# ODE attention with the exponentials stationary in P.V, and score units of 2048 and 1024 columns in turn

**Profiler page.** One profiled execution on the slowest core, in us unless ns is written; L12 is line 12 of the kernel. 1 busy time (PEld: TensorE's weight loads), 2 busy tenths in 40 slices (PEclk: granted clock), 3 DMA queues, 4 the chain that ended last, 5 costly groups with the idle time before them and its releaser, 6 DMA issues.

```text
span 9832.0 us, 128797 instructions; the slowest of 8 cores (9813.6 to 9832.0 us)
## 1 busy us (share of the span) xinstructions
PE 7398.0 (75%) x43256; PEld 3257.0 (33%) x43256; DVE 4218.8 (43%) x6329; ACT 5831.9 (59%) x5946; POOL 751.3 (8%) x650
## 2 busy tenths in 40 slices
PE   3229569965995799489939983998499759975997
PEld 2214234432332333233314332333233323322333
DVE  5554733325334433543353335333533453345334
ACT  6632322225884688368827872787288638864885
POOL 0000100001002000400030001000200130012000
PEclk9999779987997899799979996999799879987999
DMA  8741041211001001200020001000100120011004
GB/s 258 250 148 37 5 148 60 95 69 33 20 19 57 27 20 29 85 26 20 26 94 20 20 23 59 20 20 27 59 20 20 45 75 20 19 55 63 20 17 141
DMA packets 257001, 558.18 MB, mean 57 GB/s; under 512 B 87408, under 2 KB 87920, under 8 KB 256368
## 3 DMA queue, kind: packets, MB, share of 16 engines
q1 hardware_dynamic: 256368, 549.93, 17.5%
HBM read 363.20 MB, written 136.31 MB: 51 GB/s over the span
## 4 chain that ended last, share of the span: by engine, by line
PE 68%; DVE 15%; issue 7%; DMA 5%; ACT 4%; SPq 1%; DVEq 0%; POOL 0%; ACTq 0%; POOLq 0%
PE o_pV L1425 22%; PE o_pJ L1347 9%; PE o_pS L1403 7%; PE o_pS L1408 6%; PE o_pS L1474 5%; PE o_pJ L1353 5%; PE f_pS L1026 5%; PE f_pS L1045 2%; DVE o_uu L1807 2%; PE o_pV L1333 2%; ACT o_yq L1493 2%; DVE o_mqk L1624 1%; DVE o_mqk L1626 1%; DVE o_uu L1809 1%; ACT o_pp L1517 1%
## 5 line engine op out<-in xcount | busy, mean ns | idle before, releaser
L1517 ACT ACTIVATE o_pp<-o_pS,o_negc 128x1024 bf16<-128x1024 f32 x4096 | 4459.2, 1134 | 957.9 <-PE o_pS L1410 573.5
L1425 PE MATMUL o_pV<-o_pp,o_vv 128*65 128x512 bf16 x8192 | 2595.6, 399 | 3.8 <-ACT o_pp L1517 3.3
L1347 PE MATMUL o_pJ<-o_hqT,o_wq 128*128 128x512 bf16 x4096 | 1261.6, 381 | 0.0
L1530 ACT ACTIVATE o_hy<-o_uu 128x1024 bf16<-128x1024 f32 x128 | 135.2, 1056 | 1309.3 <-DVE o_uu L1809 1309.3
L1425 PEld LDWEIGHTS o_pV<-o_pp,o_vv 128*65 128x65 bf16 x8192 | 581.0, 110 | 968.8 <-issue 968.8
L1333 PE MATMUL o_pV<-id,o_yq 128*128 128x128 f16 x2048 | 209.1, 266 | 909.0 <-ACT o_yq L1493 895.6
L1403 PE MATMUL o_pS<-o_qs,o_ks 64*128 64x512 bf16 x2048 | 793.2, 388 | 73.0 <-ACT o_pp L1517 57.2
L1408 PE MATMUL o_pS<-o_qx,o_kx 64*128 64x512 bf16 x2048 | 819.6, 400 | 14.2
L1410 PE MATMUL o_pS<-o_qs,o_ks 64*128 64x512 bf16 x2048 | 823.2, 402 | 0.0
L1405 PE MATMUL o_pS<-o_qx,o_kx 64*128 64x512 bf16 x2048 | 797.8, 390 | 0.0
L1667 DVE CAST o_yf<-o_pV 65x512 bf16<-65x512 f32 x512 | 351.3, 686 | 868.1 <-PE o_pV L1425 867.8
(11 more groups left out here) (215 smaller groups left out, 8494.0 us busy)
## 6 DMA issues: line engine op xcount, KB each, us to landing
o_zt<-z_h SPq DMA_DIRECT2D x112, 512.0 KB, 3.5
f_w<-wT SPq DMA_DIRECT2D x48, 1024.0 KB, 7.6
o_wq<-wT SPq DMA_DIRECT2D x192, 256.0 KB, 3.0
acc_h<-o_ac SPq DMA_DIRECT2D x96, 512.0 KB, 2.6
o_ac<-acc_h SPq DMA_DIRECT2D x96, 512.0 KB, 4.7
wT<-p_stg SPq DMA_DIRECT2D x168, 256.0 KB, 2.1
o_qx<-o_qs SPq DMA_DIRECT2D x128, 256.0 KB, 3.8
p_w<-wgate SPq DMA_DIRECT2D x32, 512.0 KB, 10.6
```

Source lines behind the costliest of these rows:

```text
L1347: ins = te.matmul(bank[:], self.wq[b][:, "qk".index(kind), s, :], self.hqT[:, s, c * 512:(c + 1) * 512], start=(s == 0), stop=(s == 7))
L1425: ins = te.matmul(self.pV[m % 2][0:65, :], self.vv[b][:, 2 * r + j, h01 * 65:h01 * 65 + 65], self.pp[u % 4][:, j * 512:(j + 1) * 512], sta ...
L1517: se.activation(out=self.pp[u % 4][:], in_=self.pS[u % 2][:], func=ACT.Exp, scale=0.125, bias=self.negc[b][:, h01:h01 + 1]).then_inc(self. ...
```

**Old kernel.**

- time, median of 3 runs: 9840.25 us (9839.57 to 9842.19)
- the profiled execution: span of its slowest core: 9832.0 us (cores 9813.6 to 9832.0)
- TensorE busy (matmuls): 7398.0 us, 75%
- ScalarE busy: 5831.9 us, 59%
- VectorE busy: 4218.8 us, 43%
- TensorE on the chain that ended last: 68%
- VectorE and ScalarE on that chain: 15% and 4%

**Computes.**

```python
xn = layernorm(x)
h = xn + retention(xn, ...)
for _ in range(2):                       # Runge-Kutta, dt = 1/2: 8 calls of ode_func
    k1 = ode_func(z); k2 = ode_func(z + k1 * (dt / 2))
    k3 = ode_func(z + k2 * (dt / 2)); k4 = ode_func(z + k3 * dt)
    z = z + (k1 + 2 * k2 + 2 * k3 + k4) * (dt / 6.0)
out = x + z * silu(ffn(xn))

def ode_func(z, Wqkv, Wo_o, a_o, b_o):   # B, N, D = 1, 2048, 1024 on one core; 16 heads of 64
    h = dyn_tanh(z, a_o, b_o)
    qkv = bit_linear(h, Wqkv).reshape(B, N, 3, 16, 64)
    q, k, v = (qkv[:, :, 0], qkv[:, :, 1], qkv[:, :, 2])
    attn = softmax(einsum('bnhd,bmhd->bhnm', q, k) * scale, axis=-1)
    out = einsum('bhnm,bmhd->bnhd', attn, v).reshape(B, N, D)
    return bit_linear(out, Wo_o)
```

**Patch.** The exponentials become the stationary operand of P.V: per key tile and 512 queries four matmuls, each with 128 x 128 exponentials as weights and 65 columns of V streaming, and the output comes out with queries on the partitions. The copy and the transposes back fall away. The score units hold four and two key tiles in turn (PSUM tiles of four banks and two banks, one exponential for a whole unit); P.V and the projections get one bank each (in part c the first head pair uses both in turn). The projection steps of a pair are shared out so that units of two tiles take four times as many as units of four. The maxima of q and k are reduced in chunks of 512 columns as the chunks are made.

```diff
-        self.vv = [sb(f"vv{i}", [128, NT, 130], BF16) for i in range(2)]
-        self.pp = [sb(f"pp{i}", [128, 1024], BF16) for i in range(4)]
+        self.vv = [sb(f"vv{i}", [128, NT, 132], BF16) for i in range(2)]
+        self.pp = [sb(f"pp{i}", [128, (2048, 1024)[i % 2]], BF16) for i in range(4)]
...
-        self.pS = [E(nc.psum_tensor(f"o_pS{i}", [128, 1024], F32)) for i in range(2)]
-        self.pV = [E(nc.psum_tensor(f"o_pV{i}", [128, 512], F32)) for i in range(2)]
-        self.pJ = [E(nc.psum_tensor(f"o_pJ{i}", [128, 512], F32)) for i in range(2)]
+        self.pA = E(nc.psum_tensor("o_pA", [128, 2048], F32))
+        self.pB = E(nc.psum_tensor("o_pB", [128, 1024], F32))
+        self.pV = E(nc.psum_tensor("o_pV", [128, 512], F32))
+        self.pJ = E(nc.psum_tensor("o_pJ", [128, 512], F32))
+        self.pS = [self.pA]
...
+        self.units, self.first, self.ends = [], [], {}
+        for h in range(HO):
+            self.first.append(len(self.units))
+            p = 0
+            while p < 64:
+                k = min(64 - p, (4, 2)[len(self.units) % 2])
+                self.units.append((h, p, k))
+                if (p + k) // 16 > p // 16:
+                    self.ends[len(self.units) - 1] = 4 * h + (p + k) // 16 - 1
+                p += k
...
+    def half_b(self, i):
+        return self.pB[:, (i % 2) * 512:(i % 2 + 1) * 512]
+
+    def bank(self, hp, g):
+
+        return self.pV if hp == 0 and g % 2 else self.pJ
...
         hp, b = L % HP, L % 2
-        gg = 13 * L + self.gpos(hp, kind, c)
-        bank = self.pJ[gg % 2]
+        g = self.gpos(hp, kind, c)
+        gg = 13 * L + g
+        bank = self.bank(hp, g)
         if s == 0:
-            if gg >= 2:
-                te.wait_ge(self.pjf, gg - 1)
+            if hp == 0 and g >= 1:
+                if g >= 2:
+                    te.wait_ge(self.pjf, gg - 1)
+            elif gg >= 1:
+                te.wait_ge(self.pjf, gg)
             te.wait_ge(self.wl[b], 48 * (L // 2 + 1))
...
-    def pe_qk(self, te, st, n):
-        u = st * 512 + n
-        hp, r0 = divmod(n, 64)
-        h01, r1 = divmod(r0, 32)
-        ncc, r = divmod(r1, 8)
+    def scores(self, u):
+        return self.pB if u % 2 else self.pA
+
+    def pe_s(self, te, st, u):
+
+        h, p0, k = self.units[u]
+        hp, h01 = divmod(h, 2)
         L, b = st * HP + hp, (st * HP + hp) % 2
-        if r0 == 0:
+        if u == self.first[h] and h01 == 0:
             te.wait_ge(self.dup[b], 64 * (L // 2 + 1))
-        q = slice(ncc * 512, (ncc + 1) * 512)
-        ev, od = 2 * r * 128, (2 * r + 1) * 128
-        x = r * 128
         lo, hi = slice(0, 64), slice(64, 128)
-        if h01 == 0:
-            te.matmul(self.pS[u % 2][:, 0:512], self.ks[b][lo, ev:ev + 128], self.qs[b][lo, q],
-                      start=True, stop=True)
-            te.matmul(self.pS[u % 2][:, 512:1024], self.kx[b][hi, x:x + 128], self.qx[b][hi, q],
-                      start=True, stop=True).then_inc(self.s_rdy)
-        else:
-            te.matmul(self.pS[u % 2][:, 0:512], self.kx[b][lo, x:x + 128], self.qx[b][lo, q],
-                      start=True, stop=True)
-            te.matmul(self.pS[u % 2][:, 512:1024], self.ks[b][hi, od:od + 128], self.qs[b][hi, q],
-                      start=True, stop=True).then_inc(self.s_rdy)
-
-    def pe_av(self, te, st, n):
-        u = st * 512 + n
-        hp, r0 = divmod(n, 64)
-        h01, r1 = divmod(r0, 32)
-        r = r1 % 8
-        m = u // 8
+        for j in range(0, k, 2):
+            ncc, kt = divmod(p0 + j, 16)
+            q = slice(ncc * 512, (ncc + 1) * 512)
+            ev, od = slice(kt * 128, (kt + 1) * 128), slice((kt + 1) * 128, (kt + 2) * 128)
+            x = slice(kt * 64, kt * 64 + 128)
+            k0, q0, k1, q1 = ((self.ks, self.qs, self.kx, self.qx) if h01 == 0 else
+                              (self.kx, self.qx, self.ks, self.qs))
+            ins = te.matmul(self.scores(u)[:, j * 512:(j + 1) * 512],
+                            k0[b][lo, ev if h01 == 0 else x], q0[b][lo, q], start=True, stop=True)
+            if j == 0 and u >= 2:
+                ins._wait_ge(self.p_rdy, st * self.nU + u - 1)
+            ins = te.matmul(self.scores(u)[:, (j + 1) * 512:(j + 2) * 512],
+                            k1[b][hi, x if h01 == 0 else od], q1[b][hi, q], start=True, stop=True)
+        ins.then_inc(self.s_rdy)
+
+    def pe_av(self, te, st, u):
+
+        h, p0, k = self.units[u]
+        hp, h01 = divmod(h, 2)
         L, b = st * HP + hp, (st * HP + hp) % 2
-        if r0 == 0:
+        if u == self.first[h] and h01 == 0:
             te.wait_ge(self.pjf, 13 * L + 12)
-        if r == 0 and m >= 2:
-            te.wait_ge(self.yn_s, m - 1)
-        for j in range(2):
-            ins = te.matmul(self.pV[m % 2][0:65, :], self.vv[b][:, 2 * r + j, h01 * 65:h01 * 65 + 65],
-                            self.pp[u % 4][:, j * 512:(j + 1) * 512],
-                            start=(r == 0 and j == 0), stop=(r == 7 and j == 1))
-        ins.then_inc(self.av)
-
-    def pe_yt(self, te, m):
-        te.wait_ge(self.yf_s, m + 1)
-        pt = self.pV[m % 2][:].bitcast(BF16)
-        for j in range(4):
-            ins = te.transpose(pt[:, j * 128:j * 128 + 65],
-                               self.yf[m % 2][0:65, j * 128:(j + 1) * 128],
-                               self.bld.midn[0:65, 0:65])
-        ins.then_inc(self.yt_s)
-
-    @staticmethod
-    def steps(i):
-
-        return range(min(96, i * 8 // 5), min(96, (i + 1) * 8 // 5))
+        for j in range(k):
+            ncc, kt = divmod(p0 + j, 16)
+            m = st * 64 + 4 * h + ncc
+            if kt == 0:
+                self.pe_steps(te, st, u)
+                if m >= 1:
+                    te.wait_ge(self.yn_s, m)
+            for t in range(4):
+                ins = te.matmul(self.pV[:, t * 66:t * 66 + 65],
+                                self.pp[u % 4][:, j * 512 + t * 128:j * 512 + (t + 1) * 128],
+                                self.vv[b][:, kt, h01 * 66:h01 * 66 + 65],
+                                start=(kt == 0 and t == 0),
+                                stop=(kt == 15 and t == 3))
+            if kt == 15:
+                ins.then_inc(self.av)
+        if p0 % 16 != 0 and p0 // 16 == (p0 + k - 1) // 16:
+            self.pe_steps(te, st, u)
+
+    def steps(self, u):
+
+        hp = self.units[u][0] // 2
+        lo, hi = self.first[2 * hp], self.first[2 * hp + 2]
+        done = lambda n: sum(4 if v % 2 else 1 for v in range(lo, min(n, hi - 5)))
+        total = done(hi)
+        return range(96 * done(u) // total, 96 * done(u + 1) // total)
+
+    def pe_steps(self, te, st, u):
+        hp = self.units[u][0] // 2
+        if hp < 7:
+            for s in self.steps(u):
+                g, s8 = divmod(s, 8)
+                self.pe_proj(te, st * HP + hp + 1, "qkv"[g // 4], g % 4, s8)
 
     def pe_a(self, te, st):
-        self.pe_qk(te, st, 0)
-        self.pe_qk(te, st, 1)
-        for n in range(512):
-            te.wait_ge(self.p_rdy, st * 512 + n + 1)
-            if n + 2 < 512:
-                self.pe_qk(te, st, n + 2)
-            self.pe_av(te, st, n)
-            if n >= 10 and n % 8 == 2:
-                self.pe_yt(te, st * 64 + (n - 10) // 8)
-            hp, i = divmod(n, 64)
-            if hp < 7:
-                for s in self.steps(i):
-                    g, s8 = divmod(s, 8)
-                    self.pe_proj(te, st * HP + hp + 1, "qkv"[g // 4], g % 4, s8)
-                if i == 62:
-                    self.pe_bound(te, st * HP + hp + 1)
-        self.pe_yt(te, st * 64 + 63)
+        self.pe_s(te, st, 0)
+        self.pe_s(te, st, 1)
+        for u in range(self.nU):
+            hp = self.units[u][0] // 2
+            if u + 2 < self.nU:
+                self.pe_s(te, st, u + 2)
+            else:
+                te.wait_ge(self.p_rdy, st * self.nU + u + 1)
+            self.pe_av(te, st, u)
+            if hp < 7 and u == self.first[2 * hp + 2] - 3:
+                self.pe_bound(te, st * HP + hp + 1)
...
     def act_a(self, se, st):
-        for n in range(512):
-            u = st * 512 + n
-            hp, r0 = divmod(n, 64)
-            h01 = r0 // 32
+        for u in range(self.nU):
+            h, p0, k = self.units[u]
+            hp, h01 = divmod(h, 2)
             L, b = st * HP + hp, (st * HP + hp) % 2
-            if r0 == 0:
+            if u == self.first[h] and h01 == 0:
                 se.wait_ge(self.pjf, 13 * L + 13)
-            if u >= 4:
-                se.wait_ge(self.av, u - 3)
-            se.wait_ge(self.s_rdy, u + 1)
-            se.activation(out=self.pp[u % 4][:], in_=self.pS[u % 2][:], func=ACT.Exp, scale=0.125,
-                          bias=self.negc[b][:, h01:h01 + 1]).then_inc(self.p_rdy)
+            ins = se.activation(out=self.pp[u % 4][:, 0:k * 512], in_=self.scores(u)[:, 0:k * 512],
+                                func=ACT.Exp, scale=0.125, bias=self.negc[b][:, h01:h01 + 1])
```

(152 more changed lines are left out.)

**Effect.** The kernel now needs 7.2% less time.

The kernel takes 9134.96 us (median of 4 runs, 9129.04 to 9136.21) against 9839.91 us for the kernel before in the same comparison: ratio 0.9285, 95% interval [0.9271, 0.9298], 705 us less. The profiled execution spans 9134.6 us against 9832.0. Taken from the first exponential of a pass to the end of its last, attention falls from 662.1 to 576.2 us a pass (mean of eight), 688 us in all; the rest of a pass is nearly as before (between two attention parts 290 to 304 us in both).

What follows compares the result with a forecast made beforehand. TensorE was taken to bound the kernel while projections run, ScalarE afterwards. Attention was to fall from 645 to 580 us a pass, 520 us over eight passes, taken as 480 for the clock: 9360 us, range 9080 to 9760.

Steps and rivals of the forecast that it cites:

- attention after: Attention of a pass in the changed kernel: 3.4 us a couple x 171 couples, 580 us, 65 less than before.
- P.V at about 31 ns a matmul: P.V on TensorE: 24 matmuls of 65 columns per 3072 score columns take 0.77 us against 1.38.
- The strongest case on the other side: P.V on TensorE: 54 ns a matmul with new weights, 670 us a pass, 10040 us in all; slower had chance 0.12.
- Attention at 645 us a pass before: Attention loop of the kernel before: about 645 us a pass, below the 677 of exponentials and their idle time.
- ScalarE as the new bound, 530 us a pass: Exponentials in attention after: ScalarE becomes the bound, 171 couples x 3.1 us = 530 us a pass.
- The banks give back 0.3 us a couple, 50 us a pass: Single projection and P.V banks: waits at group changes and every 512 queries, charged at 0.3 us a couple.
- 40 us held back because the clock might fall with the lower load: Clock allowance on the whole kernel: 480 us of gain taken instead of the 520 over eight passes.

**Why the prediction was right, and which of its terms were mis-sized.**

The prediction of 9360 us (9080 to 9760), faster, was right in its direction and mechanism: TensorE bounded attention, P.V with stationary exponentials is cheaper on it, and part of the gain is lost at the single banks. The time came out 225 us lower, 9135 us. Four parts make up these 225: 137 us of attention before, put too low, 31 of attention after, put too high, 40 that were held back for the clock, and 17 outside attention.

The main cause is the relief of TensorE, by two parts of the change. With stationary exponentials and the copy and transposes gone, units and banks otherwise as before, the kernel went from 9506.65 to 8713.96 us: 793 us. With the chunked maxima alone it went from 9836.2 to 9506.65 us: 330 us. Against this the single banks cost 532 us (9246.29 with one bank each, 8713.96 with two, both in units of two key tiles, 1024 columns), and the long exponentials bring back 111 us (9246.29 to 9134.96): as a pair these two lost 421 us. These are four steps of one chain, so they add up by themselves, to 701 us from 9836.2; in the comparison of the two kernels it was 705, from 9839.91. In another order the single steps could have other sizes: putting the long reductions back in the changed kernel cost 307 us, close to the 330.

Term by term:

- *P.V at about 31 ns a matmul, worked out from transposes of the same width.* Right: 16 of them take 0.50 us, and in the kernels without long units TensorE's busy time fell by 109 us a pass (609.11 to 499.79). The strongest case on the other side, 54 ns each and 10040 us, did not occur. The Trainium skill, "TensorE: Matmul & The Clock Gate", section Back-to-back issue gap, gives about 81 ns for a pair of weight load and matmul at 128 columns; here the projection of V, such pairs, has starts 56 ns apart, and P.V with 65 columns 29 to 30 ns (medians). The measurement decides: each matmul brought new weights of 128 columns at that rate.
- *Attention at 645 us a pass before.* It was 662. The sum had the wait of 3.5 us for VectorE behind the long reductions, but not the clock behind it: granted 0.79 over the next 13.8 us, with the low level (1.2 GHz) for 5.9 us of it. With the maxima in chunks the wait went, and a head pair fell from 85.3 to 79.1 us, 2.7 us more than the wait; attention took 620.2 us, and with the 24.6 us of wait put back that is the 645 of the forecast. So the clock is 137 us of the miss, 17 a pass.
- *ScalarE as the new bound, 530 us a pass.* It is full only without projections; with them it is busy 67.19 of 78 us. The 530 us summed the durations of exponentials, 2.0 + 1.1 us for a couple (a unit of 2048 and one of 1024 columns). The 2.0 doesn't follow from the 597 ns at 512 columns and the 1114 at 1024 that it was said to come from: a straight line through them gives 2.15 us (and 2.21 with 1134, which the row has for the exponential), and the 597 ns is that of an activation of another stage, without a bias tile. That it lies so close to the measured 1.98 us is luck. The spans also overlap: in the last head pair, where ScalarE has no gap, a pair of heads took 64.44 us in 64 exponentials of 1024 columns (1.007 us each, though one lasts 1.12), and 62.07 us in the long and short units (mean of eight passes). Eight such are 497 us. The Trainium skill, "ScalarE: Activation LUTs", section What ACT_TABLE_LOAD costs, gives 280 ns + 0.833 ns a column, so estimated 1133 and 1986 ns, and an overlap of about 93 ns between activations back to back; the durations agree (1124 and 1982 ns), and the overlap is a little larger (117 ns, from 1124 to 1007). So doubling the columns saves less than its durations say: 2.4 us a head pair, 4%.
- *The banks give back 0.3 us a couple, 50 us a pass.* Too little. The gap between the floor of 497 and the measured 576 us is 79 us a pass, or 0.46 us a couple, and in units of two tiles the single banks cost 65 (588.9 - 523.5). In the timeline a wait of 1.06 us at the projections' bank delays the scores of the next unit, and ScalarE stands for 0.92 us: with TensorE and ScalarE nearly equally loaded (65.67 and 67.19 of 78 us) little hides it.
- *The two last terms cancelled, which is luck.* A couple was put at 3.1 us of ScalarE and 0.3 of the banks; 2.91 and 0.46 were measured. So 580 us a pass after was forecast, and 576.2 came.
- *40 us held back because the clock might fall with the lower load.* It rose, from 0.962 in attention to 0.986 (means of eight passes). A lower busy share alone did not bring it down: in units of two tiles with single banks TensorE was busy 514.64 of 587.81 us, against 624.94 of 661.01 before, at a clock of 1.00. The long waits did: with the long reductions put back in the changed kernel it was 0.955. The shorter waits are not quite free of it: in each pass of the changed kernel the clock fell to 1.2 GHz one to five times, mostly for 3.4 us, each time less than 3 us after a wait of 0.75 us or more. With some 45 waits of 0.9 us or more in a pass, most went by without a fall; why some did not stays open.

What stays open: what units of 2048 and 1024 columns would bring with two banks each wasn't tried, since the eight banks don't hold both, and the sizes of the two banks' shares of the 532 us are known only by their waits (391 us at the projections' bank, 22 at that of P.V, in units of two tiles). Of the 793 us, up to some 93 may come from the projection steps standing at other places and VectorE's statistics being spread out, which went along with the stationary exponentials.

**What to carry to other kernels.**

Price a freed PSUM bank by what it holds up: here the two banks spent on longer exponentials cost 532 us as lost double buffers and returned 111. The loop has two engines near their limit, and a wait at one reached the other. A wait of TensorE of a few microseconds is to be counted with the clock behind it: one of 3.5 us cost 6.2 us here. Where the moving operand of a matmul is wide and its stationary one narrow, exchange them and count columns again: 512 columns of exponentials per key tile became four times 65 columns of V.

**What was not expected of the hardware.**

- One wait of about 3.5 us per head pair brought the granted clock to half for 6.8 us, in some places 3.4; waits of about 1 us, 45 in a pass, left it at 0.98 to 0.99 in attention, with one to five such falls a pass.
- Exponentials that follow each other without a gap start closer than they last: 21 of 1024 columns took 21.56 us, 1.03 us each, where a single one lasts 1.11 us in the timeline of the changed kernel.
- Matmuls of 65 columns, each with its own 128 x 128 weights, start 29 to 30 ns apart; the weight loads, about 98 ns each in the trace, overlap one another.
